# The head products of one more tile on VectorE in an attention and mixture-of-experts kernel

**Trace summary.** The page is one execution under the profiler, slowest core; times in us unless marked ns, Lnnn a source line. Parts: engine busy times, 40 slices in busy tenths (PEclk is TensorE's granted clock), DMA queues, the critical chain, the costliest instruction groups (busy, mean ns, idle before and its releaser), DMA issues. The chain is left out here.

```text
span 689.4 us, 13025 instructions
## 1 busy us (share of the span) xinstructions
PE 642.2 (93%) x3714; PEld 520.4 (75%) x3714; DVE 524.3 (76%) x1173; ACT 490.0 (71%) x1697; POOL 517.4 (75%) x302
## 2 busy tenths in 40 slices
PE   8799999999999999999999995289999999999990
PEld 5478777877777787777778774178898898889880
DVE  4999999999999999999999995124465455455430
ACT  2688988998898998889889996425555455465430
POOL 4666699989988998999989987445567567576553
PEclk9999999999999999999999999599999999999996
DMA  7991122231222222111101101133555664664442
GB/s 201 346 360 42 48 101 72 79 108 72 87 94 76 96 79 84 66 40 61 33 2 33 32 2 31 32 95 110 85 141 124 114 138 87 151 142 66 68 54 31
DMA packets 57838, 63.46 MB, mean 92 GB/s; under 512 B 7449, under 2 KB 53630, under 8 KB 57776
## 3 DMA queue, kind: packets, MB, share of 16 engines
q1 hardware_dynamic: 42416, 45.66, 20.5%
q0 software_dynamic: 15360, 17.08, 14.4%
HBM read 27.57 MB, written 43.78 MB: 103 GB/s over the span
## 5 line engine op out<-in xcount | busy, mean ns | idle before, releaser
L235 POOL TENSOR_TENSOR v_prod<-w_att,v_sb 128x2048 f32<-128x2048 f32 x62 | 233.6, 3768 | 27.0 <-DVE w_att L1043 17.2
L438 POOL DMA_INDIRECT slot_table<-rows,g_slot x128 | 130.1, 1017 | 38.0 <-issue 30.8
L473 POOL DMA_INDIRECT out_dram<-y_sb,e_tok x64 | 99.5, 1555 | 64.0 <-ACT y_sb L707 49.3
L1003 DVE TENSOR_TENSOR qk_prod<-bank_qk,k_sb 128x2048 f32<-128x2048 f32 x64 | 145.7, 2277 | 2.1 <-ACT k_sb L520 2.1
L1010 DVE TENSOR_REDUCE bank_s<-qk_prod 128x128 f32<-128x2048 f32 x64 | 146.0, 2281 | 0.1
L821 PE MATMUL bank_a<-ident,v_prod 128*128 128x128 f32 x1024 | 122.3, 273 | 2.6 <-POOL v_prod L235 2.5
L821 PEld LDWEIGHTS bank_a<-ident,v_prod 128*128 128x128 f32 x1024 | 115.6, 141 | 10.4 <-POOL v_prod L235 3.1
L798 PE MATMUL bank_qk<-wqkv,xT 128*128 128x512 f32 x256 | 121.6, 597 | 0.0
L798 PEld LDWEIGHTS bank_qk<-wqkv,xT 128*128 128x128 f32 x256 | 47.3, 189 | 34.4 <-issue 30.6
L809 PE MATMUL bank_v<-wqkv,xT 128*128 128x265 f32 x256 | 67.9, 388 | 1.9 <-ACT v_sb L556 1.9
L698 ACT CAST h_hi<-hidden 128x512 fp32r<-128x512 f32 x48 | 29.9, 622 | 55.3 <-DVE hidden L1250 55.3
(11 more groups left out here) (179 smaller groups left out, 1438.3 us busy)
## 6 DMA issues: line engine op xcount, KB each, us to landing
slot_table<-fill SPq DMA_DIRECT2D x8, 1056.0 KB, 13.0
xe<-slot_table SPq DMA_DIRECT2D x16, 528.0 KB
out_dram<-x_ring SPq DMA_DIRECT2D x16, 512.0 KB
x_ring<-in_L_attn_x_dram SPq DMA_DIRECT2D x15, 512.0 KB, 3.6
w<-in_L_ffn_c_fc_dram SPq DMA_DIRECT2D x8, 768.0 KB
w<-in_L_ffn_c_proj_dram SPq DMA_DIRECT2D x8, 384.0 KB
slot_table<-rows,g_slot POOLq DMA_INDIRECT x128
out_dram<-fill SPq DMA_DIRECT2D x1, 1024.0 KB, 12.5
```

What stands on the lines that cost most here:

```text
L235: eng.tensor_tensor(v_prod[b][:, :, :].rearrange("p m (n e) -> p m n e", n=H), w_att[b][:, :, :].rearrange("p n m -> p m n").unsqueeze(3). ...
L438: pool.indirect_dma_start(out=table, out_offset=bass.IndirectOffsetOnAxis(ap=g_slot[g % SLOT_BUFS][:, j, k:k + 1], axis=0), in_=rows[:, r, ...
L473: pool.indirect_dma_start(out=out, out_offset=bass.IndirectOffsetOnAxis(ap=e_tok[n % 2][:, k:k + 1], axis=0), in_=y_sb[n % 2][:, k, :], in ...
L1003: nc.vector.tensor_tensor(qk_prod[b][:, :].rearrange("p (n m f) -> p n m f", n=H, m=H), q4, k4, ALU.mult).then_inc(qk_multiplied, 1)
```

**Starting point.**

| | before |
|---|---|
| median of 3 runs | 691.56 us (690.13 to 692.04) |
| the profiled execution | 691.26 us, span 689.4 us |
| TensorE (PE) busy | 642.2 us, 93% |
| VectorE (DVE) busy | 524.3 us, 76% |
| ScalarE (ACT) busy | 490.0 us, 71% |
| GpSimd (POOL) busy | 517.4 us, 75% |

**Task.**

```python
# x: (2, 4096, 256); H = 8 heads, D = 16
q = rotary((x @ Wq).reshape(b, s, 2 * H, D)); k = rotary((x @ Wk).reshape(b, s, 2 * H, D))
v = (x @ Wv).reshape(b, s, H, 2 * D)
def _sdpa_over_heads(q, k, v):            # per token: heads attend to heads
    scores = jnp.einsum('bsnd,bsmd->bsnm', q, k) / HEAD_DIM ** 0.25
    aw = jax.nn.softmax(scores, axis=-1)
    return jnp.einsum('bsnm,bsme->bsne', aw, v)
a = attn1 - lam * attn2
a = a * rms * ln_w + ln_b                 # rms over each head's 32 elements
return a.reshape(b, s, E) @ Wo * ...      # the factor 1 - LAMBDA_INIT is on a
# experts: softmax gate, top 2 of 8, capacity 1024 slots each
exp_x = exp_x.at[flat_e, pos_c].add(xf[tok] * vmask)
h = jnp.einsum('ecd,edf->ecf', exp_x, c_fc); a, g = jnp.split(h, 2, axis=-1)
exp_out = jnp.einsum('ecf,efd->ecd', silu(a) * g, c_proj)
out = (exp_out[flat_e, pos_c] * w).reshape(N, TOP_K, d).sum(axis=1)
```

**Change tried.**

`LAST_V` is the first tile whose head products VectorE forms. GpSimd's step leaves tile 61 out, and VectorE's step 64 takes it in, with one wait that the product of tile 60 is done.

```diff
@@ -224,7 +224,7 @@
             eng.wait_ge(s, (t - (back - 1)) * per)
 
         LAG_MAX = 20
-        LAST_V = NT - 2
+        LAST_V = NT - 3
 
         def head_products(eng, t):
```

**Effect.** New time over old: 1.0045, so close to no change.

The changed kernel takes 694.05 us (median of 9 runs, 693.42 to 696.56) against 691.33 us (10 runs, 690.13 to 692.04): a ratio of 1.0045, 95% interval 1.0033 to 1.0057. It is slower by 2.7 us.

The account below looks back on a forecast made before the run. The prediction took the kernel around the change to be bound by VectorE and what it hands on. To 691.56 us it added 1.2 to 2.29 us, taken as 1.7, giving 693.3 us, 80% range 690.6 to 695.4 us.

Parts of the forecast that it names:

- the sum's upper end of 2.29 us: At the kernel's end: if ScalarE's 7.78 us wait follows ScalarE's own progress, all 2.29 us of VectorE's delay arrive.
- Nothing is won on GpSimd: Tile 61's product ends some 1.6 us earlier than on GpSimd, but TensorE comes to it only after the delayed projection.
- VectorE's 2.29 us pass to TensorE: In VectorE's gapless step, the new product makes the scaled heads, for which TensorE's output projection waits, 2.29 us later.
- The scatters come 1.2 us later: GpSimd's next scatter needs row weights, now ready at about 412.5 us; it started at 411.31 us, would start 1.2 later.
- the sum of 1.2 to 2.29 us, taken as 1.7 us: Delay reaching the kernel's end through ScalarE's 7.78 us wait, added to 691.56 us; 1.7 us taken.
- ScalarE's progress or the scatters: What ScalarE's 7.78 us wait after the last tile follows: its own progress passes 2.29 us, the scatters pass 1.2 us.
- The other side: ScalarE's 7.78 us wait has its own end, swallows the 2.29 us and may end a microsecond earlier: 690.6 us.

**Why the prediction was right, and what in it was not.**

It was forecast that the kernel gets slower or stays, with 693.3 us as the likeliest time in a range of 690.6 to 695.4 us. It takes 694.05 us, 2.7 us more than the 691.33 us before. The direction and the first steps of the working held; the forecast was 1.7 us over before, and even the sum's upper end of 2.29 us is below what was measured. Two of its terms were too small, and the time lies in the range because the range was wide enough for that.

**The main cause.** The new product of 2.29 us stands in a step in which VectorE has no gap, ahead of two results that others wait for: the scaled heads for TensorE and the slots and row weights for GpSimd's scatters. Both come 2.3 to 2.4 us later, and the kernel takes 2.7 us more. With a product added on VectorE at that place and none taken from GpSimd, the step grew by 3.7 us and the kernel took 4.0 us more, so the longer step of VectorE is enough to cause the loss. With the change's product on VectorE but put behind both results, the kernel took 692.50 us beside 691.88 us before, a ratio of 1.0006 (0.9996 to 1.0015), so neither the engine nor the amount of work makes the loss by itself. That order of VectorE's step also moved the waits behind it and made GpSimd pause 3.4 us in its scatters, which may have won back a part; that the place alone explains all of the difference is not shown.

**Nothing is won on GpSimd: right.** The prediction held that the 3.77 us taken off GpSimd shorten nothing, since TensorE comes to that product only after a projection and the next scatter needs VectorE's row weights. With tile 61's product left out altogether and nothing added elsewhere the kernel took 691.80 us beside 691.88 us (ratio 1.0001, 0.9992 to 1.0010).

**VectorE's 2.29 us pass to TensorE: right, and somewhat more.** The projection that waits for the scaled heads came 2.4 us later. What was not in the sum: TensorE, idle for 2.60 us ahead of it, fell from 2.4 to 1.2 GHz (granted clock 0.86 over the stretch from 415 to 425 us, before 1.00), and the next sum over the heads took 3.58 us in place of 1.91 us. This is hardly the main loss: with the product put behind the scaled heads the clock fell as far in the same stretch (0.83), and nothing was lost that can be told.

**The scatters come 1.2 us later: wrong, 2.3 us.** The prediction took the scatter to start at once when its row weights are there. It starts about a microsecond after them, in both kernels. Before, GpSimd's product ended at 411.15 us and the scatter started at 411.31 us, which read like a wait for the engine; but with that product left out the scatter started only 0.1 us sooner. The wait for the slots had been hidden behind a product that ended at the same time. So this term, too, is the 2.3 us by which VectorE is late.

**How much gets through ScalarE's wait: the sum of 1.2 to 2.29 us, taken as 1.7 us, was too small.** After the last tile's work ScalarE waits 7.8 us to copy the projection of tile 62, for something that no engine shows. All of the delay gets through that wait: it ends 2.6 us later, and so does the last scatter. The prediction offered two ways, ScalarE's progress or the scatters. The runs show that the wait is for TensorE's signal, that it hangs on the scatters, and not on them alone. GpSimd issues the scatters from tile 52 on one right after another. With this run paused until the copy was done, the copy came 2.5 us after the projection's last matmul in place of 9.7 us, and the kernel took 4.4 us less (687.67 us beside 692.02 us). With the scatters alone started 4.0 us later, their run ended 2.6 us later, but the wait only 1.6 us and the time 1.1 us (692.95 us beside 691.88 us). With the chain after the scaled heads of tile 59 as late as in the change but the scatters started on time, nothing was lost that can be told, with the reserve about the pause. How the rest of the 2.7 us arises when both are late is open: one kernel that made both late cost 0.6 us, but its waits fell on other tiles and its times spread from 690.36 to 695.56 us.

**The other side did not happen.** The prediction gave a chance to a wait with an end of its own, which would swallow the delay (690.6 us). The wait ended 2.6 us later with the change and 7 us earlier with the scatters paused, so it has no such end.

**What to carry to other kernels.**

In the last steps of a software pipeline look at the order inside the step: a kernel with an operation of 2.3 us put behind what other engines wait for lost nothing that could be told, with it put ahead it lost 2.7 us. When an engine starts an operation right after another one of its own, another wait may have ended at the same time and lie hidden; what the first operation's removal brings is known only if the second wait's end is read too. A variant meant to undo one thing can move other waits as well, so compare where its engines wait before its time is taken as the price of that one thing. And a wait behind which no engine stands may hang on a stream of DMA issues: pausing that stream once took 4.4 us off a kernel of 692 us.

**What the runs showed of the hardware that was not expected.**

**TensorE's signals, and to a lesser degree VectorE's, come late while GpSimd issues scatters one after another.** In the kernel before the projection of tile 62 is issued here and ends at 426.15 us by its record, and ScalarE, which waits for nothing else, goes on at 435.83 us:

```profile
425.09 1.06 PE L844 MATMUL bank_wo<-wo_s,aT_n 128*128 128x265 f32 x4
...
432.33 0.98 POOL L438 DMA_INDIRECT slot_table<-rows,g_slot  x1 [0.30 <-issue]
433.62 0.98 POOL L438 DMA_INDIRECT slot_table<-rows,g_slot  x1 [0.30 <-issue]
```

The last scatter of the run is issued until 434.60 us, 1.2 us before. In the seven other kernels of this study the engine with the long wait goes on 0.1 to 2.1 us after the end of the last issue ahead of it. Not every signal waits for the end of the run, and VectorE's are held too (the kernel before, in the middle of the run):

```profile
422.96 0.18 PE L861 MATMUL bank_t<-ebase,ones 1*128 1x16 bf16 x1
...
426.63 0.19 DVE L1149 TENSOR_TENSOR g_sel<-g_hot,bank_t 128x32 f32<-128x32 f32 x1 [4.76 <-remote]
...
428.93 0.17 DVE L1073 TENSOR_TENSOR g_sub<-g_both 128x20 f32<-128x20 f32 x1
430.20 0.18 DVE L1081 TENSOR_TENSOR g_ln<-g_sub,rstd 128x20 f32<-128x20 f32 x1 [1.09 <-DVE g_sub L1073]
```

VectorE's operation at 426.63 us comes 3.5 us after the matmul that it needs ended. The one at 430.20 us comes 1.09 us after VectorE's own `g_sub`, the last of its inputs; in the kernel without tile 61's product this took 1.11 us, in the changed kernel nothing. One signal of ScalarE in that time was on time: the heads' factors end at 428.06 us and VectorE takes them up at 428.09 us. Why the others are late is not settled: no packet of instruction loading is recorded from 424 to 438 us in this kernel or the changed one, and the ends of matmuls are modelled in the profile.

**VectorE and GpSimd hold each other up.** The kernel keeps `bank_qk` in PSUM and `k_sb`, `w_att` and `v_sb` in SBUF, its two kinds of on-chip memory. A scatter's issue on GpSimd takes 1.01 us beside a product of VectorE with one input in PSUM (`bank_qk`), and 2.52 us beside one with both inputs in SBUF (`w_att`, `v_sb`), in the kernel before:

```profile
397.69 2.27 DVE L1003 TENSOR_TENSOR qk_prod<-bank_qk,k_sb 128x2048 f32<-128x2048 f32 x1
398.54 1.01 POOL L438 DMA_INDIRECT slot_table<-rows,g_slot  x1 [0.17 <-issue]
...
412.76 2.52 POOL L438 DMA_INDIRECT slot_table<-rows,g_slot  x1 [0.31 <-issue]
```

The second scatter ran beside the head product of VectorE from 412.14 to 414.43 us. The Trainium skill, SBUF — State Buffer, section "Who interferes with whom", states that a VectorE instruction with two SBUF inputs contends with a GpSimd instruction that reads SBUF; the trace agrees, with 2.52 us against 1.01 us. The same section reports that `tensor_tensor` did not stall the DMA in an earlier probe; for indirect scatters these rows say otherwise, and the measurement decides. The other direction showed too: the small operation on VectorE that took 1.70 us in place of 0.15 us ended with GpSimd's product (412.20 and 412.16 us).
